# An attention and mixture-of-experts layer on eight cores: three kinds of TensorE steps placed later in the order of the work

**Profiler page.** The page is one execution under the profiler, slowest core; times in us unless marked ns, Lnnn a source line. Parts: engine busy times, 40 slices in busy tenths (PEclk is TensorE's granted clock), DMA queues, the critical chain, the costliest instruction groups (busy, mean ns, idle before and its releaser), DMA issues.

```text
span 720.8 us, 16201 instructions; the slowest of 8 cores (711.5 to 720.8 us)
## 1 busy us (share of the span) xinstructions
PE 663.1 (92%) x5826; PEld 453.5 (63%) x5826; DVE 326.1 (45%) x888; ACT 292.8 (41%) x506; POOL 240.1 (33%) x227
## 2 busy tenths in 40 slices
PE   5878899999999999999997976999999999999995
PEld 2465685776866857668574554666657565747562
DVE  4447777867767678657667631101001010214000
ACT  1474752735527436264152101333333333333342
POOL 1253512523336224230350323342434333431404
PEclk9788999999999999999999996999999999999998
DMA  8999999999999999999999958999999999995618
GB/s 187 216 189 191 183 161 114 157 156 116 184 124 141 168 106 159 102 115 151 104 137 107 168 114 252 326 235 283 214 282 194 298 226 285 226 291 110 100 34 135
DMA packets 49254, 126.87 MB, mean 176 GB/s; under 512 B 7568, under 2 KB 7952, under 8 KB 49168
## 3 DMA queue, kind: packets, MB, share of 16 engines
q0 software_dynamic: 30064, 68.22, 67.3%
q1 hardware_dynamic: 18672, 56.72, 29.1%
q10 hardware_dynamic: 432, 0.82, 0.4%
HBM read 132.67 MB, written 58.11 MB: 265 GB/s over the span
## 4 chain that ended last, share of the span: by engine, by line
PE 76%; DMA 7%; ACT 6%; issue 5%; DVE 3%; POOL 2%; DVEq 0%; SPq 0%; POOLq 0%; ACTq 0%
PE P L722 17%; PE P L738 14%; PE P L686 12%; PE P L642 7%; PE P L698 6%; PE P L535 6%; PE P L709 2%; DMA out<-yb,meta 2%; DMA wk_st<-wkT 2%; PE P L748 2%; DMA metad<-ext,pos 1%; ACT x2T L1135 1%; PE P L565 1%; DMA xs<-x2rd,meta 1%; ACT ret L1093 1%
## 5 line engine op out<-in xcount | busy, mean ns | idle before, releaser
L722 PE MATMUL P<-xst,ew 128*128 128x288 bf16 x1024 | 134.8, 289 | 2.4 <-ACT yb L1180 1.2
L686 PE MATMUL P<-x2T,wgu_sb 128*128 128x256 bf16 x1024 | 116.8, 273 | 0.8 <-DVE xr L1002 0.6
L722 PEld LDWEIGHTS P<-xst,ew 128*128 128x128 bf16 x1024 | 98.4, 98 | 30.1 <-issue 5.8
L1025 DVE COPY xst<-P 128x1024 bf16<-128x1024 bf16 (+1 forms) x40 | 25.5, 638 | 192.7 <-PE P L709 192.7
L738 PE MATMUL P<-ew,hT 128*128 128x512 bf16 x512 | 111.8, 379 | 0.0
L686 PEld LDWEIGHTS P<-x2T,wgu_sb 128*128 128x128 bf16 x1024 | 98.2, 98 | 13.8 <-issue 1.2
L1160 ACT ACTIVATE hT<-P 128x288 bf16<-128x288 f32 x128 | 51.6, 411 | 102.1 <-PE P L722 92.6
L738 PEld LDWEIGHTS P<-ew,hT 128*128 128x128 bf16 x512 | 50.1, 98 | 58.9
L1279 POOL DMA_INDIRECT out<-yb,meta x32 | 50.5, 1577 | 106.9 <-ACT yb L1171 99.7
L1229 POOL TENSOR_TENSOR rstd<-gtmp,mhalf 128x16 bf16<-128x16 f32 x16 | 46.8, 2926 | 111.8 <-DVE gtmp L849 111.8
L1171 ACT ACTIVATE yb<-P,meta 128x512 f32<-128x512 f32 x64 | 44.0, 687 | 69.2 <-PE P L738 67.4
(11 more groups left out here) (137 smaller groups left out, 856.0 us busy)
## 6 DMA issues: line engine op xcount, KB each, us to landing
wbd<-we POOLq DMA_DIRECT2D x48, 512.0 KB
ew<-wbd SPq DMA_DIRECT2D x48, 512.0 KB
xr<-x SPq DMA_DIRECT2D x16, 512.0 KB, 16.4
out<-xr SPq DMA_DIRECT2D x16, 512.0 KB, 20.8
stage<-wl SPq DMA_DIRECT2D x16, 512.0 KB, 27.2
wgu_sb<-wgu POOLq DMA_DIRECT2D x1, 4096.0 KB, 61.7
x2rd<-x SPq DMA_DIRECT2D x16, 256.0 KB
ew<-we POOLq DMA_DIRECT2D x2, 2048.0 KB, 48.6
```

The costliest lines, as they stand in the source:

```text
L686: mm = e.matmul(bank[:, GT * j:GT * j + GT], wgu[:, 2048 * k + col:2048 * k + col + 128], x2T[g % 2][:, GT * k:GT * k + GT], start=(k == 0 ...
L722: mm = e.matmul(bank[:, 0:HC], ew[e_ % 3][:, 1024 * k + 128 * f_:1024 * k + 128 * f_ + 128], xst[e_ % 2][:, CAP * k + HC * c:CAP * k + HC ...
```

**Timings so far.**

| | before |
|---|---|
| median of 3 runs | 724.38 us (722.13 to 726.26) |
| the profiled execution | 722.37 us, span 720.8 us on the slowest core (core 7) |
| spans of the eight cores | 711.5 to 720.8 us |
| TensorE busy over the span | 663.1 us (92%) |
| TensorE busy, 60 to 370 us | 296.2 us of 310 us, granted clock 1.00 |
| ScalarE busy, 210 to 240 us | 18.52 of 30 us |
| VectorE busy, 210 to 240 us | 24.00 of 30 us |
| GpSimd busy, 210 to 240 us | 12.96 of 30 us |
| share of TensorE in the chain that ended last | 76% |

**Reference program.**

```python
x = x + attn(layernorm(x), wq, wk, wv, w1, w2, gn_scale, gn_bias)
x = x + moe(layernorm(x), router_w, w1, w2, shared_gate_up, shared_down, shared_gate_w)

# attn: retention with 16 heads of 64, S = 2048, D = 1024
scores = einsum('bsnd,btnd->bnst', q, k) * decay
ret = einsum('bnst,btnd->bsnd', scores, v)
norm = (ret - ret.mean(-1)) / sqrt(ret.var(-1) + 1e-05)      # per head
out = silu(x @ w1) + norm * gn_scale + gn_bias;  return out @ w2

# moe: 8 experts, the best 2 for each row, F = 1024
probs = softmax(xf @ router_w);  topw, topi = top_k(probs, 2)
routed = sum over the chosen experts of weight * (silu(xf @ w1[e]) @ w2[e])
gate, up = split(xf @ shared_gate_up)
shared = sigmoid(xf @ shared_gate_w) * ((silu(gate) * up) @ shared_down)
```

**Modification.**

`gnst` of the first tile moves from 0.505 to 0.55, behind the group's last gate-and-up step `gu` (0.505). `tr2` and `rt` of the second tile move from 1.04 and 1.051 to 1.175 and 1.25, which is 0.175 and 0.25 of the next group. `first` and `choose` move from 0.052 and 0.199 to 0.26 and 0.265. In the last interleaved group the last `dn` moves from 0.988 to 1.2, between that `tr2` and `rt`. In the turning order `dn` (6, 0, 0) moves ahead of `rt0`. The work is the same. In the position of a group the neighbours of the moved steps are: `q` 0.019, 0.04, 0.041 and 0.129; `ln1` 0.162 and 0.166 (the next group's input; groups 1 to 6 only); `v` 0.173; `sc` 0.177; the first `gu` 0.214.

```diff
 AT = {
     "t0": (-0.05, 0.162, 0.315, 0.029, 0.166, 0.756),
-    "t1": (0.019, 0.04, 0.041, 0.129, 0.173, 0.177, 0.282, 0.297, 0.357, 0.372, 0.378, 0.447, 0.471, 0.505, 0.597,
+    "t1": (0.019, 0.04, 0.041, 0.129, 0.173, 0.177, 0.282, 0.297, 0.357, 0.372, 0.378, 0.447, 0.471, 0.55, 0.597,
            0.612, 0.622, 0.665, 0.72, 0.721, 0.828, 0.872, 0.959, 0.991),
     "t2": (0.283, 0.3, 0.332, 0.339, 0.345, 0.363, 0.37, 0.502, 0.625, 0.653, 0.698, 0.662, 0.804, 0.739, 0.863, 0.933, 0.939, 0.989,
-           1.04, 1.051),
+           1.175, 1.25),
     "b": (0.214, 0.315, 0.345, 0.505, 0.682, 0.86, 0.89, 0.988),
-    "r": (0.052, 0.199, 0.287, 0.431, 0.556, 0.335, 0.601, 0.79, 0.834, 0.87, 1.032, 1.585, 1.614),
+    "b7": (0.214, 0.315, 0.345, 0.505, 0.682, 0.86, 0.89, 1.2),
+    "r": (0.26, 0.265, 0.287, 0.431, 0.556, 0.335, 0.601, 0.79, 0.834, 0.87, 1.032, 1.585, 1.614),
...
-            put(s, "b", [[("gu", s - 2, m)] for m in range(4)]
+            put(s, "b" if s + 1 < NG else "b7", [[("gu", s - 2, m)] for m in range(4)]
...
-             st20, om11, ln20, st21, gu6[3], tr20, ln21, k6, rt0, tr21, p6, ("dn", 6, 0, 0), o6, v6,
+             st20, om11, ln20, st21, gu6[3], tr20, ln21, k6, ("dn", 6, 0, 0), rt0, tr21, p6, o6, v6,
```

**Estimate beforehand.** The prediction took TensorE to set the pace, so that only its waits count: 18.5 - 5.5 - 2.2 = +10.8 us, giving 735.2 us, range 728 to 743 us, with 0.87 for slower by over 0.5%.

**Effect.** New time over old: 1.041, so slower.

The changed kernel takes 756.87 us (median of 4 runs, 749.61 to 770.74); the kernel before took 724.76 us beside it (4 runs, 722.13 to 726.26). The ratio is 1.041, with a 95% interval of 1.036 to 1.047: slower by 4.1%, and three times the forecast of +10.8 us. The 770.74 us belong to a run in the chip's second, slower state, in which cores of one die show a lower clock, and the ratio goes by the fast runs alone. The profiled execution took 755.41 us, its span 753.9 us on the slowest core, here core 0; the eight cores spanned 741.2 to 753.9 us. In the changed file every source line after the table of positions is one higher: L687 is `gu`, L664 the router product, L620 the statistics product, L1136 the copy to `x2T`, L1063 the normalization in `ln1`, L799 its VectorE step.

The account below looks back on a forecast made before the run.

Parts of the forecast that it names:

- TensorE sets the pace in the interleaved groups: Interleaved groups, 60 to 370 us: TensorE busy 296 of 310 us at full clock, so only its waits change.
- The first `gu` starts 3.7 us later, because ScalarE normalizes before it copies: Five groups with `ln1` and `gu`: copy to `x2T` follows second `ln1`, `gu` 3.7 us later each, +18.5 us.
- The statistics product's wait and the router's go away: Interleaved groups: statistics waits in seven groups vanish, -5.5 us; router waits of 9.6 us in nine places are hidden too.
- The sum over the five groups: 18.5 us of later starts, less the statistics' waits, and nothing else: Interleaved groups: +18.5 us of later `gu` starts less 5.5 us of statistics waits, with the work itself unchanged.
- The turning order gains 2.2 us: Turning order: a `dn` covers waits of 1.35, 0.80 us and one more; last router product waits 1.35 us anew: -2.2 us.
- The way to the other side: First `gu`: second `ln1` free early, copy done before TensorE arrives, kernel near 712 us; faster by over 0.5%: 0.07.

Follow-up runs that it names:

- a kernel with the late turn: The kernel before with only the second tile's turn and router product, and `first` and `choose`, moved as in the change: 760.58 us, ratio 1.030.

**Why the prediction was right in its direction and wrong in its size.**

The forecast was +10.8 us, to 735.2 us, with a range of 728 to 743 us; the measured change is +32 us, to 756.9 us (ratio 1.041).

*Main cause.* In five groups the second tile's turn was put behind both `ln1` steps. Each engine takes its pieces in order, so ScalarE sat at the second `ln1`, which waits for VectorE and GpSimd, before it copied the turned tile, and TensorE waited 4.79 us at the first `gu` product. TensorE's granted clock then fell to 0.50, and that `gu` took 5.0 to 6.6 us (by group and core) instead of 3.67 us. Together a group went from 47.4 to 53.3 us. On a chip on which the kernel before took 737.0 us and a kernel with the late turn 760.6 us, putting the turn's position alone back gave 738.3 us and 47.6 us a group; moving `ln1` alone behind the turn on every engine that has a piece of it, with TensorE's order left as changed, gave 737.2 us and 48.5 us.

*TensorE sets the pace in the interleaved groups.* Right: it was busy for 294.5 of the 310 us from 60 to 370 us (296 by the prediction) at a clock of 1.00.

*The first `gu` starts 3.7 us later, because ScalarE normalizes before it copies.* Right. From the statistics product to the first `gu` it was 3.50 us before (225.21 to 228.71 us) and 7.18 us after (241.92 to 249.10 us): +3.68 us. The step before it in the chain was read rightly too, down to ScalarE's second normalization, which waits for VectorE and GpSimd.

*The statistics product's wait and the router's go away.* Right: 5.5 us became 0.9 us and 9.6 us became 0.9 us, and when the late turn and routing were put in without the statistics' move, a group took 54.5 us instead of the 53.3 and 53.5 us of the changed kernel's two traces. In the one group with `gu` and no `ln1`, though, `gu` waits 1.39 us in the router's place.

*The sum over the five groups: 18.5 us of later starts, less the statistics' waits, and nothing else.* This is the step that failed. It counted only the wait and held everything behind it at its old duration. In these five groups it comes to 18.5 us less five waits of 0.8 us, 14.5 us, and they lost 30.1 us. The main missing term is the clock: with the wait filled by products that nobody reads, `gu` took 3.65 us at a granted clock of 1.00, and a group 51.3 us instead of 53.3 us, so that 2.0 us for each group, some 10 us in all, are the price of having been idle at that place. The Trainium skill describes this in "TensorE: Matmul & The Clock Gate", section "HAM oscillation — how this bites in real kernels": a matmul kernel whose TensorE waits for DMA between short bursts starts every burst at half rate. The trace agrees, with a wait for ScalarE in the place of the DMA: the clock is 0.50 in the first 2.9 us after it. Two more missing terms are smaller: 2.6 us of waits for VectorE's `pb`, the scores times the decay, over the five groups, and 1.0 us for the router product's own 0.2 us a group, which now runs behind `gu`. The waits for `pb` stand in every trace with the late router product and routing arithmetic, that with the turn put back included, and in no trace without them. Some 2 us of the 30.1 us stay unassigned.

*The turning order gains 2.2 us.* Wrong in sign. From the last-but-one group's router product to the first expert product the median core took 68.1 us before and 72.4 us after; 1.7 us of that is a down product that moved into the stretch, so 2.6 us are lost. Moving the two down products alone gave a ratio of 1.0034 (0.9999 to 1.0068), so at most a small loss of the time is theirs. The forecast counted the waits that are covered and one new wait, and not the product that counts the rows of each expert. Its wait rose from 0.2 to 1.7 us (by core) to 2.8 us: VectorE's routing arithmetic of the last two tiles takes as long as before, and two down products instead of three stand in that stretch.

*The way to the other side, a copy done before TensorE arrives.* It did not happen, and the price set on it, all removed waits as gain, was too high as well: with the turn put back, the router's wait of 0.96 us turned up as a wait of 1.06 us at the score product, and a group took 47.6 us where it had taken 47.4 us. Behind the groups TensorE then waited 2.0 to 10.2 us, on seven of the eight cores, for the DMA of the first rows gathered for the experts, which the changed kernel does on no core. The kernel only drew level with the one before.

**What to carry to other kernels.**

In a list that all engines walk in order, place a step by the queue of every engine that has a piece of it: the question is not when TensorE has the turn done but what ScalarE has to finish, and wait for, before it may copy it. When a change opens a new wait of several microseconds on a TensorE that was kept busy, add the work behind it at the lower clock to the sum; a filler or a shorter wait tells the two terms apart. A short wait that repeats in every period can be one engine's lag: here, moving the product that showed it handed it to the next one.

**What was not expected of the hardware.**

- A wait of 4.79 us per period (4.18 to 4.27 us in the first group) was enough to bring the granted clock from 1.00 to 0.50 each time, in all five groups on all cores. With `ln1` moved behind the turn, the wait was 1.39 us, and the `gu` after it took 3.65 us as ever. The length of the slow `gu` was not constant (5.0 to 6.6 us), and so the group time varied from 52.6 to 54.1 us where it had varied by 0.3 us before.
- The kernel before took 724.8, 737.0 and 726.9 us in three sessions; the second and third are two different chips. The changed kernel took 756.9 us in the first session and 757.0 us on the third's chip, and the nearest kernel to it on the second's, 1.2 us a group slower in its trace, took 760.6 us. So the chip on which the kernel before was 12 us slower did not slow the kernel with the late turn by as much. Why is open.
- Single stretches of 0.5 to 10.5 us in which TensorE waited for nothing that the profile shows take, from 80 to 360 us, 0.4 to 1.0 us a core in the three traces whose groups have the 4.79 us wait. They take 2.4 us in the kernel before, 2.5 us with only the two down products moved, 4.2 us with the turn put back, 3.9 us with `ln1` behind the turn and 4.6 us with the wait filled. So the kernels with the long wait have fewer of them, on all three chips or sessions, and among the others the last three, which ran on the chip with the 737.0 us, have more. What these stretches are stays open.
